# A four-layer graph kernel on one core: in the first layer the weighted sum of a group moves among the projections of the next group

## The chip, the cores and the metric

The kernel runs on one NeuronCore of one Trainium2 chip. The metric is the time that the device takes for one execution, in microseconds (us); lower is better. In this text PE is the tensor engine, DVE or VectorE the vector engine, ACT or ScalarE the activation engine, POOL the GpSimd engine, SP the engine that issues the DMAs. Each has its own queue of instructions and works through it in order; they wait for each other by semaphores.

## The reference

The input x is 64 x 128 x 256 (64 batches, 128 nodes, 256 features), adj a 128 x 128 matrix of zeros and ones. Each of four layers adds its result to x, after a layer norm and a ReLU. Cut to what matters here:

```
h = relu(layernorm(x))
q, k, v = h @ Wq.T, h @ Wk.T, h @ Wv.T            # layer 0
rel = adj.T * (q @ k^T);  rel = rel / norm(rel, axis=2)
x = x + rel @ v
h = relu(layernorm(x))
q, k, v = h @ Wq + bq, h @ Wk + bk, h @ Wv + bv   # layer 1: 8 heads
attn = softmax(q k^T / sqrt(32) + (1 - adj) * -1e9)
x = x + (attn v) @ Wo + bo
x = x + graph_attention(relu(layernorm(x)))       # layer 2
x = x + norm_adj @ (relu(layernorm(x)) @ W) + b   # layer 3
```

## The kernel before

x stays in SBUF for the whole run. The 64 batches are worked in G = 16 groups of GB = 4 batches (512 columns), one layer after the other. Nothing schedules the work: each engine's queue is written out by hand, and every hand-over is a semaphore wait, so the order in the code is the order on each engine. Most groups of a layer run in a hardware loop (`Fori`), the first and last ones are unrolled.

Matmuls in fp32r use split operands: `h_hi` is h rounded (a cast), `h_lo` is h minus `h_hi` (a subtraction), and a product is the sum of hi x hi, hi x lo and lo x hi. There is one `h_t`, one `h_hi`, `h_lo` pair and one set of PSUM banks for each purpose.

A group g of layer 0 goes through these steps; the helpers bear the names used in the text.

- Statistics of the rows of group g + 2 on VectorE (`stats`, L568 to L575), then on POOL `rstd_part` (L1103 `veps`, L1108 the power -0.5 called rstd, L1111 `nmr`), then `normalise` on ScalarE (L877, into `xn`), eight transposes on PE (`turn`, L257, banks 5 and 6), and the ReLU copy to `h_t` on ScalarE (`h_part`, L883). VectorE makes `h_hi` (`hi_part`, L580, a cast) and `h_lo` (`lo_part`, L584).
- Projections by Wq.T Wk on PE (`proj_t`, L233): eight 512-column products with `h_hi` ("high"), four with `h_lo` ("low"). ScalarE copies them to `buf_a` (L903).
- The relation product `h_t` x `buf_a` on PE (L288, float32, bank 4), masked by adj on VectorE (L639, `rel`), its split `rel_hi` on ScalarE (L908) and `rel_lo` on VectorE (L643), and its squares `rel2` on ScalarE.
- The value projections `v0(0)` and `v0(1)` on PE (L242, twelve 256-column products each, banks 2 and 3), split into `v_hi` (L895, ScalarE) and `v_lo` (L631, VectorE).
- The sums of squares on PE (L298, bank 7), copied by VectorE (L647, `nrm`), and the power -0.5 on POOL (L1136, `rnrm`).
- The weighted sum rel @ v on PE in two halves (`apply_rel`, L313, six products each, into banks 2 and 3 again), and the residual update on VectorE (L654), scaled by `rnrm`. Its semaphore is `fin0`. The value projections of the next group write the same banks, so they wait for it.

In the kernel before all of this for group g, weighted sum and update too, comes ahead of the projections of group g + 1 on PE. After group 0, PE transposes the scaled adjacency and multiplies the value bias by Wo (L321, L323), which VectorE takes over (`setup_adj`, L625, L626), ScalarE casts five staged weights (L916, L917) and POOL subtracts their low parts (L1141, L1142). VectorE's small setup ops (L610 to L619) stand before group 0's own. Layer 1 begins with k and q projections of its group 0 on PE (`project_qk`, L334), which wait for the last `fin0`; their copies (L940, L951); the scores (L363); and on VectorE, after the last update, the preparation of layer 2's weights (L667 to L670), one `stats`, and the first mask (L679).

## Time and profile before

| | |
|---|---|
| median of 3 runs | 811.26 us (809.85 to 811.79) |
| the profiled execution, its own time | 811.56 us |
| its span (first to last instruction) | 809.7 us |
| PE busy | 720.5 us (89%) |
| DVE busy | 664.1 us (82%) |
| ACT busy | 529.2 us (65%) |
| POOL busy | 502.0 us (62%) |

By stretch of the profiled execution, busy us of each engine:

| stretch, us from the span's start | PE | DVE | ACT | POOL |
|---|---|---|---|---|
| 0 to 31 (loads, setup, group 0 of layer 0) | 19.86 | 16.33 | 13.33 | 8.64 |
| 31 to 210.7 (groups 1 to 15 of layer 0) | 167.78 | 123.88 | 93.48 | 59.65 |
| 210.7 to 590 (layer 1) | 347.89 | 333.93 | 273.08 | 304.34 |
| 590 to 725 (layer 2) | 111.10 | 126.32 | 105.82 | 70.31 |
| 725 to 809.7 (layer 3) | 73.84 | 63.66 | 43.49 | 59.04 |

The span lies 1.9 us under the time of its own execution, which lies 0.3 us over the median. A busy share is an average over stages with different limits; what the change moves lies in the first two stretches and in the first microseconds of the third.

### The profile page before, as it was taken

The numbers are of one execution on the slowest core, as the hardware profiler recorded it, in microseconds if no ns is written. First come the engines' busy times: TensorE is split into PE (matmuls) and PEld (weight loads), VectorE is DVE, ScalarE is ACT, GpSimd is POOL, SyncE is SP. The second block draws the span as 40 slices with busy tenths as digits, with TensorE's granted clock in tenths as the row PEclk, the third lists the DMA queues.
The fourth block names the chain that finished last, engine by engine and source line by source line (L and its number), as shares of the span: only waits on it lengthen the run. The fifth ranks groups of instructions, "written<-read, shape, count | busy, mean of one in ns | idle before, by whom it ended". The sixth has DMA issues, their size and how long they took to land.

```text
span 809.7 us, 18967 instructions
## 1 busy us (share of the span) xinstructions
PE 720.5 (89%) x6545; PEld 641.9 (79%) x6545; DVE 664.1 (82%) x1405; ACT 529.2 (65%) x870; POOL 502.0 (62%) x480
## 2 busy tenths in 40 slices
PE   5899999999689999999999999999788888877997
PEld 4888888888577888888888888888677777667997
DVE  4666667676778999999999999999489999969884
ACT  2655545545367777777777777777478888855662
POOL 1633232323178888998888888888445555546982
PEclk9999999999979999999999999999899999999999
DMA  7441000000000000000000000000000000001333
GB/s 226 154 130 51 0 0 0 0 0 0 1 2 1 2 0 0 0 0 0 0 0 0 0 0 0 0 0 0 1 1 0 0 0 0 0 1 53 130 104 130
DMA packets 20915, 19.97 MB, mean 25 GB/s; under 512 B 1696, under 2 KB 20768, under 8 KB 20896
## 3 DMA queue, kind: packets, MB, share of 16 engines
q1 hardware_dynamic: 20896, 19.73, 7.5%
q8 instruction: 10, 0.16, 0.1%
q14 instruction: 9, 0.07, 0.0%
HBM read 11.34 MB, written 8.39 MB: 24 GB/s over the span
## 4 chain that ended last, share of the span: by engine, by line
PE 46%; issue 22%; DVE 17%; ACT 6%; POOL 6%; DMA 1%; SPq 1%; DVEq 0%; POOLq 0%; ACTq 0%
PE ps L242 15%; PE ps L334 12%; PE ps L374 6%; PE ps L363 5%; DVE h_lo L692 4%; DVE st L568 3%; PE ps L524 3%; POOL rstd L1108 2%; PE ps L387 2%; PE ps L466 2%; ACT h_t L883 2%; ACT h_hi L887 2%; DVE xs L794 2%; PE ps L257 2%; DVE xs L800 2%
## 5 line engine op out<-in xcount | busy, mean ns | idle before, releaser
L1152 POOL TENSOR_TENSOR pr<-wstage,mx 128x1024 f32<-128x1024 f32 x64 | 120.8, 1898 | 41.7 <-DVE mx L687 41.7
L1159 POOL TENSOR_TENSOR pr<-pr,rinv 128x1024 f32<-128x1024 f32 x64 | 120.1, 1899 | 7.2 <-DVE rinv L703 7.2
L877 ACT ACTIVATE xn<-xs,nmr,rstd 128x256 f32 (+1 forms) x192 | 99.3, 590 | 7.0 <-POOL nmr L1111 7.0
L679 DVE TENSOR_TENSOR wstage<-ps,maskb 128x1024 f32<-128x1024 f32 x64 | 76.2, 1212 | 21.5 <-PE ps L363 21.5
L568 DVE BATCH_NORM_STATS2 st<-xs 128x6 f32 (+1 forms) x256 | 89.4, 411 | 5.4 <-DMA xs<-in_x_dram 4.4
L1103 POOL TENSOR_TENSOR veps<-mv,eps_c 128x4 f32<-128x4 f32 x64 | 25.5, 399 | 104.7 <-DVE mv L575 104.7
L930 ACT ACTIVATE pr<-pr 128x1024 f32<-128x1024 f32 x64 | 67.7, 1060 | 21.3 <-POOL pr L1152 21.3
L925 ACT ACTIVATE pr_t<-ps 128x512 f32<-128x512 f32 x128 | 69.6, 597 | 16.4 <-PE ps L374 16.4
L687 DVE TENSOR_REDUCE mx<-wstage 128x8 f32<-128x1024 f32 x64 | 76.2, 1211 | 0.5
L696 DVE TENSOR_REDUCE sums<-pr 128x8 f32<-128x1024 f32 x64 | 75.1, 1194 | 0.0
L374 PE MATMUL ps<-ident,pr 128*128 128x128 f32 x512 | 70.0, 280 | 3.5 <-POOL pr L1159 1.9
L1136 POOL TENSOR_TENSOR rnrm<-nrm,expo 128x4 f32<-128x4 f32 x16 | 31.7, 1979 | 66.6 <-DVE nrm L647 66.6
L1108 POOL TENSOR_TENSOR rstd<-veps,expo 128x4 f32<-128x4 f32 x64 | 66.0, 1031 | 2.8 <-ACT xn L877 2.8
L374 PEld LDWEIGHTS ps<-ident,pr 128*128 128x128 f32 x512 | 56.7, 142 | 13.0 <-issue 4.1
L242 PE MATMUL ps<-v_hi,h_hi 128*128 128x256 f32 x256 | 56.3, 301 | 8.7 <-DVE xs L654 8.7
L242 PE MATMUL ps<-w_hi,h_hi 128*128 128x258 f32 (+1 forms) x192 | 40.8, 295 | 16.2 <-DVE h_lo L773 15.4
L242 PEld LDWEIGHTS ps<-v_hi,h_hi 128*128 128x128 f32 x256 | 40.0, 193 | 17.0 <-DVE xs L654 14.8
L257 PE MATMUL ps<-ident,xn 128*128 128x128 f32 x384 | 50.2, 274 | 2.5 <-DVE wstage L679 2.5
L242 PE MATMUL ps<-v_lo,h_hi 128*128 128x256 f32 x256 | 51.7, 284 | 0.0
L242 PE MATMUL ps<-v_hi,h_lo 128*128 128x256 f32 x256 | 51.7, 284 | 0.0
L242 PEld LDWEIGHTS ps<-w_hi,h_hi 128*128 128x128 f32 x192 | 30.6, 195 | 21.9 <-issue 21.9
L257 PEld LDWEIGHTS ps<-ident,xn 128*128 128x128 f32 x384 | 43.9, 142 | 2.7 <-DVE wstage L679 2.7
(154 smaller groups left out, 2047.9 us busy)
## 6 DMA issues: line engine op xcount, KB each, us to landing
xs<-in_x_dram SPq DMA_DIRECT2D x16, 512.0 KB, 3.5
out_dram<-xs SPq DMA_DIRECT2D x15, 512.0 KB, 2.9
out_dram<-xs SPq DMA_DIRECT2D x2, 256.0 KB, 2.2
wq<-in_L_gnn_Wq_dram SPq DMA_DIRECT2D x1, 256.0 KB, 3.8
wk<-in_L_gnn_Wk_dram SPq DMA_DIRECT2D x1, 256.0 KB, 4.1
wv<-in_L_gnn_Wv_dram SPq DMA_DIRECT2D x1, 256.0 KB, 4.0
w_o<-in_L_gnn_Wo_dram SPq DMA_DIRECT2D x1, 256.0 KB, 5.2
wstage<-in_L_gnn_Wq_dram SPq DMA_DIRECT2D x1, 256.0 KB, 5.4
```

The source lines that it names most:

```text
L242: m = pe.matmul(o, h[:, c, cols], w[:, c, :], start=(i == 0 and c == 0), stop=(i == 2 and c == C - 1), skip_group_check=True)
L257: m = pe.transpose(ps[:, bank + c, nodes(b)], xn[:, b, c * P:(c + 1) * P], ident[:])
L334: m = pe.matmul(ps[:, bank + f, :], w[:, c, cols], h[:, c, :], start=(i == 0 and c == 0), stop=(i == 2 and c == C - 1), skip_group_check=True)
L374: m = pe.transpose(ps[:, 4 + f, nodes(r)], pr[:, half, b2, r, f, :], ident[:])
L568: i = dve.bn_stats(st[:, b, :], xg(g, b, 1))
L679: dve.tensor_tensor(sc[:, b2], ps[:, 0:R, b2 * C * N:(b2 + 1) * C * N].rearrange("p r (f n) -> p r f n", f=C), maskb[:].unsqueeze(1).unsqu ...
L687: dve.tensor_reduce(mx[:, b2, :], sc[:, b2].rearrange("p r f n -> p (r f) n"), AX_X, ALU.max).then_inc(S("max_ready"), 1)
L696: dve.tensor_reduce(sums[:, 2 * half + b2], pr[:, half, b2].rearrange("p r f n -> p (r f) n"), AX_X, ALU.add)\
L877: i = act.activation(xn[:, b, :], xg(g, b, 1), ACT.Identity, bias=nmr[:, 0, b:b + 1], scale=rstd[:, 0, b:b + 1])
L1108: pool.tensor_tensor(rstd[:, slot], veps[:], expo[:], ALU.pow).then_inc(rstd_done, 1)
L1152: pool.tensor_tensor(pr[:, half, b2].rearrange("p r f n -> p (r f) n"), sc[:, b2].rearrange("p r f n -> p (r f) n"), bcol(mx[:, b2, :], N) ...
L1159: pool.tensor_tensor(t, t, bcol(rinv[:, 2 * half + b2, :], N), ALU.mult).then_inc(S("prob_ready"), 1)
```

## The change

In layer 0 the weighted sum and the update of group g - 1 move into group g, for all groups but the first. PE does the first half of it between the high and the low projections of group g, and the second half after the transposes of group g + 1. Then come the relation product, both halves of the value projections, and the sums of squares. The last group's weighted sum moves behind the whole q projection of layer 1's group 0; there q is done before k. VectorE, ScalarE and POOL follow the new order. VectorE's cast of the next `h_hi` now waits for both value halves, as they read the old one. Groups 0 to 3 are unrolled. The adjacency setup moves into group 3, VectorE's small setup ops into group 1, and the weight splits to groups 2, 3 and 4.

**PE, the hardware loop of layer 0.** `ps` is PSUM; `a_hi` and `o_hi`, `o_lo` are the buffers of `v_hi`, `v_lo` and of `rel_hi`, `rel_lo`. Before, in one pass of the loop:

```order
L233 MATMUL ps<-h_hi,m_hi 128x512 [waits hi_ready]
...
L233 MATMUL ps<-h_lo,m_hi 128x512 [waits lo_ready]
...
L242 MATMUL ps<-v_hi,h_hi 128x256 [waits fin0]
...
L288 MATMUL ps<-buf_a,h_t 128x128 [waits gt_ready]
...
L257 MATMUL ps<-ident,xn 128x128 [waits xn_ready]
...
L294 ISA [waits rel_lo_ready]
L313 MATMUL ps<-a_hi,o_hi 128x256 [waits v_lo_ready]
...
L298 MATMUL ps<-ones,rel 128x1 [waits rel2_ready]
...
L313 MATMUL ps<-a_hi,o_hi 128x256 [waits v_lo_ready]
```

Now:

```order
L233 MATMUL ps<-h_hi,m_hi 128x512 [waits hi_ready]
...
L317 ISA [waits rel_lo_ready]
L321 MATMUL ps<-a_hi,o_hi 128x256 [waits v_lo_ready]
...
L233 MATMUL ps<-h_lo,m_hi 128x512 [waits lo_ready]
...
L257 MATMUL ps<-ident,xn 128x128 [waits xn_ready]
...
L321 MATMUL ps<-a_hi,o_hi 128x256 [waits v_lo_ready]
...
L292 MATMUL ps<-buf_a,h_t 128x128 [waits gt_ready]
...
L242 MATMUL ps<-v_hi,h_hi 128x256 [waits fin0]
...
L305 MATMUL ps<-ones,rel 128x1 [waits rel2_ready]
```

Both halves of the weighted sum (`a_hi,o_hi`) are now those of the group before; they stand between the projections' two parts and behind the transposes. The wait for `fin0` now comes behind the relation product, which has no value half ahead of it any more.

**VectorE, the same loop.** Before:

```order
L568 BN_STATS st<-xs 128x6
...
L631 TENSOR_TENSOR a_hi<-ps,a_hi 128x512 [waits v_hi_ready]
...
L639 TENSOR_TENSOR rel<-ps,adj_n 128x512 [waits rel_done]
L643 TENSOR_TENSOR o_lo<-rel,o_hi 128x512 [waits rel_hi_ready]
...
L631 TENSOR_TENSOR a_hi<-ps,a_hi 128x512 [waits v_hi_ready]
L580 CAST h_hi<-h_t 128x1024 [waits ht_ready]
L647 COPY nrm<-ps 128x4 [waits nrm_done]
L584 TENSOR_TENSOR h_lo<-h_t,h_hi 128x1024 [waits hi_ready]
L654 ISA [waits rnrm_ready,out0_done]
L654 SCALAR_TENSOR_TENSOR xs<-ps,rnrm,xs 128x256
```

Now:

```order
L652 TENSOR_TENSOR a_hi<-ps,a_hi 128x512 [waits v_hi_ready]
L663 ISA [waits rnrm_ready,out0_done]
L663 SCALAR_TENSOR_TENSOR xs<-ps,rnrm,xs 128x256
...
L671 TENSOR_TENSOR rel<-ps,adj_n 128x512 [waits rel_done]
...
L588 BN_STATS st<-xs 128x6
...
L600 CAST h_hi<-h_t 128x1024 [waits ht_ready,v_done]
...
L652 TENSOR_TENSOR a_hi<-ps,a_hi 128x512 [waits v_hi_ready]
L680 TENSOR_TENSOR o_lo<-rel,o_hi 128x512 [waits rel_hi_ready]
L604 TENSOR_TENSOR h_lo<-h_t,h_hi 128x1024 [waits hi_ready]
L684 COPY nrm<-ps 128x4 [waits nrm_done]
```

The update (`xs`) has moved from the end of a pass to its start. The statistics stand behind the masking, and the cast to `h_hi` behind them, with `v_done` added to its wait; `h_lo` comes last but one.

**PE, from the end of layer 0 into layer 1.** Before, behind the loop:

```order
L334 MATMUL ps<-h_hi,k1_hi 128x512 [waits lo_ready,fin0,hi_ready,su_lo]
...
L334 MATMUL ps<-h_hi,q1_hi 128x512 x2
...
L334 MATMUL ps<-h_hi,k1_hi 128x512 x2
...
L334 MATMUL ps<-h_hi,q1_hi 128x512 x2
...
L363 MATMUL ps<-buf_b,buf_a 128x128 [waits k_ready,q_ready]
```

Now:

```order
L347 MATMUL ps<-h_hi,q1_hi 128x512 [waits lo_ready,hi_ready,su_lo]
...
L347 MATMUL ps<-h_hi,q1_hi 128x512 x2
...
L321 MATMUL ps<-a_hi,o_hi 128x256 [waits v_lo_ready,rel_lo_ready]
...
L321 MATMUL ps<-a_hi,o_hi 128x256 [waits v_lo_ready]
...
L347 MATMUL ps<-h_hi,k1_hi 128x512 [waits fin0]
...
L347 MATMUL ps<-h_hi,k1_hi 128x512 x2
...
L383 MATMUL ps<-buf_b,buf_a 128x128 [waits k_ready,q_ready]
```

The whole q projection now stands ahead of the last group's two halves of the weighted sum, and only the k projection waits for `fin0`.

**The diff**, cut (context left out at "..."):

```diff
@@ -272,33 +272,38 @@
             pe.wait_ge(su_dve, 1)
-            def l0(g, first):
+            def l0(g, setup=None):
+                first = isinstance(g, int) and g == 0
                 pe.wait_ge(hi_ready, g + 1)
                 proj_t(0, m_hi, m_lo, "hi")
+                if not first:
+                    apply_rel(g - 1, 0)
                 pe.wait_ge(lo_ready, g + 1)
                 proj_t(0, m_hi, m_lo, "lo").then_inc(S("g_done"), 1)
-                if first:
-                    pe.wait_ge(su_dve, 2)
-                else:
-                    pe.wait_ge(S("fin0"), g)
-                v0(0)
+                if not first:
+                    turn(g + 1, 5)
+                    apply_rel(g - 1, 1)
+                if setup:
+                    setup()
...
                 m.then_inc(S("rel_done"), 1)
+                if first:
+                    pe.wait_ge(su_dve, 2)
+                else:
+                    pe.wait_ge(S("fin0"), g)
+                v0(0)
+                if first:
+                    turn(1, 5)
                 v0(1)
-                turn(g + 1, 5)
-                pe.wait_ge(S("rel_lo_ready"), g + 1)
-                pe.wait_ge(S("v_lo_ready"), 2 * g + 1)
-                apply_rel(0)
...
                 m.then_inc(S("nrm_done"), 1)
-                pe.wait_ge(S("v_lo_ready"), 2 * g + 2)
-                apply_rel(1).then_inc(S("out0_done"), 1)
             def v0(half):
@@ -306,24 +311,32 @@
                     m = proj_n(half_bank(2, b), (h_hi, h_lo), nodes(b), v0_hi, v0_lo)
                 m.then_inc(S("v_done"), 1)
-            def apply_rel(half):
+            def apply_rel(g, half):
+                if half == 0:
+                    pe.wait_ge(S("rel_lo_ready"), g + 1)
+                pe.wait_ge(S("v_lo_ready"), 2 * g + half + 1)
...
                                       skip_group_check=True)
-                return m
-            l0(0, True)
...
+            def turn_adj():
+                pe.wait_ge(S("nrm_ready"), 3)
+                pe.wait_ge(su_dve, 3)
+                pe.transpose(ps[:, 7, 0:N], adj_s[:], ident[:])
+                for c in range(C):
+                    m = pe.matmul(ps[:, 7, D:2 * D], bv_rep[:, c, :], w_o[:, c, :], start=(c == 0), stop=(c == C - 1))
+                m.then_inc(su_pe, 1)
+            for g in range(3):
+                l0(g)
+            l0(3, turn_adj)
+            with pe.Fori(4, G) as g:
+                l0(g)
             def project_f(bank, f, w_hi, w_lo, name):
@@ -342,10 +355,17 @@
...
                 if isinstance(g, int) and g == 0:
+                    for f in range(C):
+                        project_f(0, f, q1_hi, q1_lo, "q_done")
+                    apply_rel(G - 1, 0)
+                    apply_rel(G - 1, 1)
                     pe.wait_ge(S("fin0"), G)
-                for f in range(C):
-                    project_f(2, f, k1_hi, k1_lo, "k_done")
-                    project_f(0, f, q1_hi, q1_lo, "q_done")
+                    for f in range(C):
+                        project_f(2, f, k1_hi, k1_lo, "k_done")
+                else:
+                    for f in range(C):
+                        project_f(2, f, k1_hi, k1_lo, "k_done")
+                        project_f(0, f, q1_hi, q1_lo, "q_done")
             def scores(g, half):
@@ -603,21 +623,22 @@
...
             lo_part(0)
+            stats(1, 1, x_in, 32)
             split(v0_hi[:], v0_lo[:], ps[:, 2:4, 0:D]).then_inc(su_dve, 1)
-            stats(1, 1, x_in, 32)
-            dve.wait_ge(w_in2, 16 * len(loads2))
...
-            dve.tensor_scalar(adj_s[:], adj_n[:], dis[:, 0:1], None, ALU.mult).then_inc(su_dve, 1)
+            def setup_vectors():
+                dve.wait_ge(w_in2, 16 * len(loads2))
...
+                dve.tensor_scalar(adj_s[:], adj_n[:], dis[:, 0:1], None, ALU.mult).then_inc(su_dve, 1)
             def setup_adj():
@@ -631,21 +652,9 @@
                 dve.tensor_tensor(v_lo[:, cols], ps[:, 2 + half, :], f32(v_hi[:, cols]), ALU.subtract)\
                    .then_inc(S("v_lo_ready"), 1)
-            def l0(g, stats_args, between=None):
-                if stats_args:
-                    stats(g + 2, *stats_args)
-                v_lo_part(g, 0)
-                dve.wait_ge(S("rel_done"), g + 1)
-                dve.tensor_tensor(rel[:].rearrange("p (b n) -> p b n", b=GB),
-                                  ps[:, 4, :].rearrange("p (b n) -> p b n", b=GB),
-                                  bc(adj_n[:], GB), ALU.mult).then_inc(S("rel_ready"), 1)
-                dve.wait_ge(S("rel_hi_ready"), g + 1)
-                dve.tensor_tensor(rel_lo, rel[:], f32(rel_hi), ALU.subtract).then_inc(S("rel_lo_ready"), 1)
+            def out0(g, between=None):
                 v_lo_part(g, 1)
-                hi_part(g + 1)
-                dve.wait_ge(S("nrm_done"), g + 1)
-                dve.tensor_copy(nrm[:], ps[:, 7, 0:GB]).then_inc(S("nrm_ready"), 1)
-                lo_part(g + 1)
@@ -655,11 +664,37 @@
                                                  rnrm[:, b:b + 1], xg(g, b, 1), ALU.mult, ALU.add)
                 i.then_inc(S("fin0"), 1)
-            l0(0, (2, x_in, 48), setup_adj)
...
+            def l0(g, stats_args, between=None):
+                if not (isinstance(g, int) and g == 0):
+                    out0(g - 1, between)
+                dve.wait_ge(S("rel_done"), g + 1)
+                dve.tensor_tensor(rel[:].rearrange("p (b n) -> p b n", b=GB),
+                                  ps[:, 4, :].rearrange("p (b n) -> p b n", b=GB),
+                                  bc(adj_n[:], GB), ALU.mult).then_inc(S("rel_ready"), 1)
+                stats(g + 2, *stats_args)
+                if not (isinstance(g, int) and g == 0):
+                    dve.wait_ge(S("v_done"), 2 * g + 2)
+                    hi_part(g + 1)
+                v_lo_part(g, 0)
+                dve.wait_ge(S("rel_hi_ready"), g + 1)
+                dve.tensor_tensor(rel_lo, rel[:], f32(rel_hi), ALU.subtract).then_inc(S("rel_lo_ready"), 1)
+                if not (isinstance(g, int) and g == 0):
+                    lo_part(g + 1)
+                dve.wait_ge(S("nrm_done"), g + 1)
+                dve.tensor_copy(nrm[:], ps[:, 7, 0:GB]).then_inc(S("nrm_ready"), 1)
+                if isinstance(g, int) and g == 0:
+                    hi_part(1)
+                    lo_part(1)
+            l0(0, (2, x_in, 48))
+            l0(1, (3, x_in, 64), setup_vectors)
+            l0(2, (4, x_in, 80))
+            l0(3, (5, x_in, 96), setup_adj)
+            with dve.Fori(4, G - 2) as g:
...
             l0(G - 1, (1, S("fin0"), 2))
+            out0(G - 1)
             for c in range(C):
@@ -895,29 +930,44 @@
                 act.activation(v_hi[:, 2 * half * D:2 * (half + 1) * D], ps[:, 2 + half, :], ACT.Copy)\
                    .then_inc(S("v_hi_ready"), 1)
-            def l0(g, nxt):
-                first = isinstance(g, int) and g == 0
-                if not first:
-                    normalise(g + 1, nxt)
+            def split_hi(k):
+                hi, src = (staged[k][0], wstage[:, k]) if k < len(staged) else (o1_hi, flat(w_o[:]))
+                act.activation(flat(hi[:]), src, ACT.Copy).then_inc(su_hi, 1)
+            def l0(g, nxt, parts=()):
                 act.wait_ge(S("g_done"), g + 1)
                 act.activation(buf_a[:], ps[:, 0:2, :], ACT.Copy).then_inc(S("gt_ready"), 1)
-                if first:
-                    normalise(g + 1, nxt)
-                v_hi_part(g, 0)
+                if isinstance(g, int) and g == 0:
+                    normalise(1, 1)
+                for k in parts:
+                    split_hi(k)
+                if not (isinstance(g, int) and g == 0):
+                    act.wait_ge(S("rel_done"), g + 1)
+                    h_part(g + 1, 5)
                 act.wait_ge(S("rel_ready"), g + 1)
                 act.activation(rel_hi, rel[:], ACT.Copy).then_inc(S("rel_hi_ready"), 1)
-                v_hi_part(g, 1)
                 act.activation(rel2[:], rel[:], ACT.Square).then_inc(S("rel2_ready"), 1)
-                h_part(g + 1, 5)
-            l0(0, 1)
+                v_hi_part(g, 0)
+                if isinstance(g, int) and g == 0:
+                    h_part(1, 5)
+                    v_hi_part(0, 1)
+                if nxt is not None:
+                    normalise(g + 2, nxt)
+                if not (isinstance(g, int) and g == 0):
+                    v_hi_part(g, 1)
+            l0(0, 2)
+            l0(1, 3)
             act.wait_ge(w_in2, 16 * len(loads2))
-            for i, (hi, lo) in enumerate(staged):
-                act.activation(flat(hi[:]), wstage[:, i], ACT.Copy)
-            act.activation(o1_hi[:], w_o[:], ACT.Copy).then_inc(su_hi, 1)
-            with act.Fori(1, G - 1) as g:
-                l0(g, g + 1)
-            l0(G - 1, 0)
+            l0(2, 4, (0, 1))
+            l0(3, 5, (2, 3))
+            l0(4, 6, (4,))
+            with act.Fori(5, G - 2) as g:
+                l0(g, g + 2)
+            l0(G - 2, 0)
+            l0(G - 1, None)
             def take_turned(p, j):
@@ -953,10 +1003,16 @@
             def l1(g, nxt, first=False):
-                take_k(g, 0)
-                take_q(g, 0)
-                take_k(g, 1)
-                take_q(g, 1)
+                if first:
+                    take_q(g, 0)
+                    take_q(g, 1)
+                    take_k(g, 0)
+                    take_k(g, 1)
+                else:
+                    take_k(g, 0)
+                    take_q(g, 0)
+                    take_k(g, 1)
+                    take_q(g, 1)
@@ -1135,12 +1191,21 @@
                 pool.wait_ge(S("nrm_ready"), g + 1)
                 pool.tensor_tensor(rnrm[:], nrm[:], expo[:], ALU.pow).then_inc(S("rnrm_ready"), 1)
-            l0(0)
-            pool.wait_ge(su_hi, 1)
-            for i, (hi, lo) in enumerate(staged):
-                pool.tensor_tensor(flat(lo[:]), wstage[:, i], f32(flat(hi[:])), ALU.subtract)
-            pool.tensor_tensor(o1_lo[:], w_o[:], f32(o1_hi[:]), ALU.subtract).then_inc(su_lo, 1)
-            with pool.Fori(1, G) as g:
+            def split_lo(k):
+                lo, src, hi = ((staged[k][1], wstage[:, k], staged[k][0]) if k < len(staged)
+                               else (o1_lo, flat(w_o[:]), o1_hi))
+                pool.wait_ge(su_hi, k + 1)
+                return pool.tensor_tensor(flat(lo[:]), src, f32(flat(hi[:])), ALU.subtract)
+            for g in range(6):
+                l0(g)
+                if g in (2, 3):
+                    split_lo(2 * g - 4)
+                    split_lo(2 * g - 3)
+                if g == 4:
+                    split_lo(4).then_inc(su_lo, 1)
+            with pool.Fori(6, G) as g:
                 l0(g)
```

## Rows read from the trace of the kernel before

**Rows 1.** The waits, layer 0 from 103 to 190 us: total us, times, longest.

```profile
PEld ps L242 <- DVE xs L654: 8.5, 8, 1.1
```

**Rows 2.** Timeline, one group of layer 0, PE: start, us, engine, line, op.

```profile
118.52 1.95 PE L288 MATMUL ps<-buf_a,h_t 128*128 128x128 f32 x16
...
120.22 0.49 PE L242 MATMUL ps<-v_hi,h_hi 128*128 128x256 f32 x2
...
121.74 1.03 PE L257 MATMUL ps<-ident,xn 128*128 128x128 f32 x8
...
123.55 0.95 PE L298 MATMUL ps<-ones,rel 128*128 128x1 f32 x8
...
124.36 0.49 PE L313 MATMUL ps<-a_hi,o_hi 128*128 128x256 f32 x2
...
125.15 0.63 PE L233 MATMUL ps<-h_hi,m_hi 128*128 128x512 f32 x2
...
127.03 1.10 PE L233 MATMUL ps<-h_lo,m_hi 128*128 128x512 f32 x4
...
128.75 0.51 PE L242 MATMUL ps<-v_hi,h_hi 128*128 128x256 f32 x2 [0.62 <-DVE xs L654]
```

**Rows 3.** Timeline, the same group on VectorE, ScalarE and POOL.

```profile
120.50 0.69 DVE L639 TENSOR_TENSOR rel<-ps,adj_n 128x512 f32<-128x512 f32 x1 [0.46 <-PE ps L288]
...
123.85 2.07 ACT L877 ACTIVATE xn<-xs,nmr,rstd 128x256 f32 x4
124.00 0.69 DVE L580 CAST h_hi<-h_t 128x1024 fp32r<-128x1024 f32 x1 [0.74 <-ACT h_t L883]
...
124.73 1.23 DVE L584 TENSOR_TENSOR h_lo<-h_t,h_hi 128x1024 fp32r<-128x1024 f32 x1
...
124.84 1.98 POOL L1136 TENSOR_TENSOR rnrm<-nrm,expo 128x4 f32<-128x4 f32 x1 [4.31 <-DVE nrm L647]
...
127.03 1.66 DVE L654 SCALAR_TENSOR_TENSOR xs<-ps,rnrm,xs 128x256 f32 x4 [1.08 <-POOL rnrm L1136]
128.16 1.02 ACT L903 ACTIVATE buf_a<-ps 128x1024 f32<-128x1024 f32 x1 [2.24 <-PE ps L233]
128.61 1.40 DVE L568 BATCH_NORM_STATS2 st<-xs 128x6 f32 x4
...
130.91 1.03 POOL L1108 TENSOR_TENSOR rstd<-veps,expo 128x4 f32<-128x4 f32 x1
...
132.09 0.20 POOL L1111 TENSOR_TENSOR nmr<-neg_mean,rstd 128x4 f32<-128x4 f32 x1
```

**Rows 4.** Timeline: first relation product, and the starts of groups 1 and 15.

```profile
20.74 1.95 PE L288 MATMUL ps<-buf_a,h_t 128*128 128x128 f32 x16
...
31.07 1.41 PE L233 MATMUL ps<-h_hi,m_hi 128*128 128x512 f32 x2
...
195.63 0.63 PE L233 MATMUL ps<-h_hi,m_hi 128*128 128x512 f32 x2
```

**Rows 5.** Timeline, from layer 0 into layer 1.

```profile
209.04 1.66 DVE L654 SCALAR_TENSOR_TENSOR xs<-ps,rnrm,xs 128x256 f32<-128x256 f32 x4 [0.97 <-POOL rnrm L1136]
...
210.85 1.19 PE L334 MATMUL ps<-h_hi,k_hi 128*128 128x512 f32 x2 [3.42 <-DVE xs L654]
...
220.02 2.36 DVE L679 TENSOR_TENSOR wstage<-ps,maskb 128x1024 f32<-128x1024 f32 x2 [2.53 <-PE ps L363]
```

**Rows 6.** Stretches: width, PE, PEld, DVE, ACT, POOL busy, PEclk, DMA.

```profile
31.00:33.00 2.00, 2.00 (x6) 1.57 (x5) 1.34 (x4) 1.74 (x4) 2.00 (x3) 0.54 0.81 259
210.00:213.00 3.00, 2.15 (x5) 1.80 (x6) 2.83 (x8) 0.00 (x0) 0.00 (x0) 0.56 0.00 0
```

**Rows 7.** One line's instructions in layer 1: duration ns min/median/max, starts.

```profile
L692 DVE TENSOR_TENSOR h_lo<-h_t,h_hi x16: 1226/2046/2083, 232.8 to 560.8; 128x1024 fp32r<-128x1024 f32 x16
```

**Rows 8.** Timeline, VectorE and POOL in layer 2.

```profile
662.40 1.03 POOL L1108 TENSOR_TENSOR rstd<-veps,expo 128x4 f32<-128x4 f32 x1
662.89 0.69 DVE L762 SCALAR_TENSOR_TENSOR e<-e 128x512 f32<-128x512 f32 x1
```

31 lines of the change are left out of this document (12 added, 19 removed).

## The prediction

> **What bounds the kernel now.** I read the waits of layer 0 first, then one group of it on the tensor engine, then the same group on the other engines, then the ends of the layer. All times are microseconds.
>
> The wait that ends last in a group is that of the first value projection for the residual update of the group before: 8.5 over 8 groups on PE's weight side [rows 1]. PE leaves the last projection at 127.03 plus four products (eight take 1.88, so 0.94), that is 127.97, and starts the value projections at 128.75 [rows 2]. The update itself, 1.66 long, starts at 127.03 and waits for the norms' power on POOL, 1.98, which starts only at 124.84 [rows 3]. So the chain is: sum of squares, power, update, value projection. A group lasts (195.63 - 31.07)/14 = 11.75 [rows 2, 4]. PE's pieces, by the starts in [rows 2]: relation product 1.70, two value halves of 1.52 each, transposes and first apply half 1.81, sums of squares 0.81, second apply half 0.79, projections 1.88 + 0.94: 10.97, of which some 0.1 is waiting. The pause of 0.78 is what a new order can win, at most 14 x 0.8 = 11 in the layer.
>
> **The change, part by part.**
> *Steady group.* The work is the same; its order is another. I count from the start R of the relation product, which now directly follows the second apply half. (1) That half's end releases the update. A reader on another engine starts 0.19 after PE has moved on (127.97 to ACT's 128.16), and this update started 0.21 after its releaser (126.82 to 127.03) [rows 3]; I take 0.25. (2) The update, 1.66, and 0.06 to PE (128.69 to 128.75): R+1.97. PE is free at R+1.70, so it still stands for 0.27. (3) Two value halves, 3.04, less 0.09 for the one start that falls away: R+4.92. (4) Now VectorE's split cast of the next h must wait for those products, since they read the old one: +0.19, cast 0.69, +0.1 to PE: R+5.90. PE had the sums of squares (0.81) meanwhile, done at R+5.73. (5) High projections 1.88, apply 0.79, low projections 0.94, transposes and apply 1.81: 5.42: the next R is at 11.3. That is 0.45 less than 11.75, and 14 groups give **-6.3**.
> What lies beside it: ScalarE's copy of the projections (1.02 [rows 3]) is covered by transposes and apply half (1.81 after a lead of 0.19); the low part of h follows the cast by 0.69 + 0.69 + 1.23 = 2.6 and is wanted 1.88 + 0.79 = 2.7 after PE's restart; the power, released behind it, ends by R+8.4 + 0.2 + 1.98 = 10.6, and the update wants it at 11.5. Were those covers gone, the first to be late would be the low part, with 0.1 to 0.2 in hand.
> *The second loop.* In the same group masking starts at R+1.98 (118.52 to 120.50), takes 0.69, the statistics follow, the rstd power starts 2.30 after them (128.61 to 130.91) at R+4.98, nmr ends 1.38 later at R+6.36, then the normalise of 2.07 [rows 3], and behind it on ScalarE's queue the second v_hi (at most 0.69, as a 512-column pass), then v_lo 0.69: R+9.9. The second apply half wants it at 11.3 - 0.79 = R+10.5. Half a microsecond is left.
> *Start.* The first relation product no longer has a value half ahead of it and starts where it did, at 20.74 [rows 4], since it waits for the same copy. Then 1.70, value half 1.52, transposes 0.95 (the 1.81 less an apply half and the small wait), value half 1.52, sums 0.81: 27.2; +0.2, the small copy of the norms 0.1, cast 0.69, +0.1: group 1 starts at 28.3 instead of 31.07. **-2.8**. VectorE's nine setup ops move into group 1, between its v_lo and the update; none is wider than 256 columns, and a 256-column statistics pass takes 1.40/4 = 0.35 [rows 3], so 3.1 at most. VectorE is free from 28.3 - 0.1 + 1.23 + 0.69 = 30.1 to the update at 28.3 + 5.4 + 0.25 = 33.9. Costed at nothing; past 3.8 it would hold up the update.
> *Adjacency setup* goes from the gap after group 0 into group 3, ahead of the relation product, and the update waits for it there. PE: a transpose and two 128x256 products; one of 128x128 in float32 takes 1.70/8 = 0.21, so 0.1 + 2 x 0.43 = 1.0. VectorE: two ops, each under the 0.69 of a 128x512 pass; 0.6 together. Both lie on the path: **+1.6** (bounds 1.0 and 2.4).
> *Weight splits.* Five ScalarE casts of 512 columns (under 0.7 each, where 1024 take 1.02) stand in groups 2 to 4 between its copy of the projections, done near R-0.5, and the h copy at R+2: two at most, 1.4, fit. POOL's five subtractions, two at most in a group, follow a power that ends near R-0.7; even at 2 each, as long as that power, they end by R+3.3, ahead of the statistics' ops at R+4.6. Nothing. No DMA moves; SP's queue is untouched.
> *Hand-over to layer 1.* The last group's update now has to wait: its apply halves stand behind the whole q projection, and that waits for the low part of h. From R of group 15 (which is its start + 5.4): cast at 5.11, then 0.69 + 0.69 + 0.69 + 1.23 to the low part, 8.4; q, twelve 512-column products at 1.88/8 each, 2.8; two halves 1.6; 0.2; update 1.66: 14.7, or 20.1 after the group's start. Before it was 209.04 + 1.66 - 195.63 = 15.1 [rows 4, 5]: 5.0 later. Behind the update VectorE still has the preparation of layer 2's weights and one statistics before the first mask. It then stood idle 2.53 before 220.02 [rows 5], so 5.0 - 2.5 = **+2.5** reaches the first mask, which everything in layer 1 follows. The reordered q and k and their copies end earlier than that and are hidden.
> *Clock.* PE's granted clock was 0.54 and 0.56 of full, between its levels of 1.2 and 2.4 GHz, in 31-33 and 210-213 [rows 6]: after short pauses in the first groups, and after the 3.4 of idle before 210.85 [rows 5]. The low stretches lose 2 x 0.46 = 0.9 and 3 x 0.44 = 1.3. In the kernel before the first was covered by the update's wait, and the second mostly by VectorE's preparation. Now group 1 runs on PE's own chain, and q stands ahead of the update, after a pause of 2.7. So I add 0.9 and 1.3, **+2.2**; the bounds are nothing (no low stretch) and about 1.6 + 2.8 (all of it at half).
> *Sum:* -6.3 - 2.8 + 1.6 + 2.5 + 2.2 = -2.8. From the profiled execution's 811.56 that is 808.8; the median of the runs is 0.3 below that execution, so 808.5. A measurement of this kernel tells apart about 0.3%, or 2.4.
>
> **A port between VectorE and POOL.** The same power on 128x4 takes 1.03 for rstd and 1.98 for rnrm. The latter starts while VectorE subtracts h_lo (two SBUF operands, 124.73 to 125.96) and ends 0.86 after it [rows 3]. The other way round, that h_lo subtraction takes 1.23 in layer 0 and up to 2.08 in layer 1, where POOL works on wide tiles [rows 7]. So each holds the other off. In the new order rstd (R+4.98) and the cast (R+5.11) nearly coincide. Against a long wait speaks one pair in layer 2: rstd runs from 662.40 for 1.03, and VectorE's op on e (two SBUF operands), at 662.89, takes its plain 0.69 [rows 8]. I take no cost here.
> The Trainium skill (SBUF — State Buffer, section Who interferes with whom) says that whichever of the two begins first has the shared pair for its whole instruction and the other fully blocks. Rows 7 agree with it, rows 8 do not for this power. By that rule the cast would wait for rstd's end, and the forecast would be rival C's.
>
> **The rivals.**
> A, the forecast: faster, 805 to 808.8; chance 0.55, with 808.5 for its middle cost of the clock.
> B, the gain is eaten: the steady group wins as said, but hand-over and clock take it. With both low stretches at their full 4.4 instead of 2.2, and 0.1 more at one of the four crossings of engines in each of 14 groups (1.4), it is 808.5 + 2.2 + 1.4 = 812. For it: pauses before q are certain. Against: the crossings are measured. A mild form of C belongs here too. Chance 0.28.
> C, slower: the cast waits for the rstd power. It comes 0.13 behind it by my count and would stand until R+6.01, so 0.9 longer on the chain in each group: 14 x 0.9 = 12.6, 821. If instead the cast is first, rstd ends 0.86 after it (R+6.66) and nmr falls into the next subtractions (rel_lo, h_lo): nmr comes 0.9 to 2.0 late, less the 0.5 in hand, 0.4 to 1.5 a group, 814 to 830. It decides from 0.4 a group upwards. For: rnrm and rows 7. Against: rows 8. Chance 0.17 together.
> D, the change does nothing: not so; the order of the instructions is another on four engines. Its only trace would be that PE still waits for the update as before, which needs the apply halves to be late; VectorE's operands for them are ready over 1 ahead (first half) and 0.5 ahead (second). Within B.
>
> **How the numbers follow.** 808.5 is A's. Downwards: no low clock gives 806.3, and the crossings 0.1 shorter 1.4 less, 804.9. Upwards B reaches 812 and the mild end of C 814. I give 805.0 to 813.0, leaving out the rest of C and a sliver below. Faster by over 0.3% means under 808.8, so A: 0.55; within, to 813.7: 0.28; slower 0.17.
>
> **What would show it.** Groups of layer 0 at 11.3 apart, with two short pauses on PE (before the value projections, before the projections of h) in place of one; group 1 near 28.3; a group 3 longer by 1.6; group 15's start near 188 to 190; the last update of layer 0 some 20 after it; the mask with no PE wait before it, VectorE busy up to it, near 216 to 217. Wrong, if the cast lasts more than 0.69 or rstd more than 1.03, if the second apply half waits for v_lo, or if layers 1 to 3 change their length.

## The result, and the profile after it

The changed kernel takes 803.32 us (median of 5 runs, 802.38 to 806.28), the kernel before 811.09 (5 runs beside them): the ratio is 0.9916, with a 95% interval of 0.9891 to 0.9942. That is below the forecast of 808.5 and outside its range of 805.0 to 813.0. The direction was right, the size was less than half of what came. The profiled execution of the changed kernel took 802.38.

The page of the changed kernel, its span and the busy time of each engine (us, share, instructions):

```profile
span 800.4 us, 18889 instructions
PE 714.3 (89%) x6545; PEld 640.0 (80%) x6545; DVE 662.3 (83%) x1405; ACT 527.4 (66%) x870; POOL 486.3 (61%) x480
```

The waits of layer 0 from 103 to 184 us (total, times, longest), the line that answers to [rows 1]:

```profile
PEld ps L242 <- DVE xs L663: 2.0, 8, 0.3
```

The wait of the value projections for the update is there as before, at 2.0 instead of 8.5 over 8 groups. One group on all engines (start, us, engine, line, operation; the wait before it in brackets), which answers to [rows 2, 3]:

```profile
129.08 0.73 PE L233 MATMUL ps<-h_hi,m_hi 128*128 128x512 f32 x2
...
131.06 0.40 PE L321 MATMUL ps<-a_hi,o_hi 128*128 128x256 f32 x2
...
131.75 1.10 PE L233 MATMUL ps<-h_lo,m_hi 128*128 128x512 f32 x4
...
132.69 1.04 PE L257 MATMUL ps<-ident,xn 128*128 128x128 f32 x8
...
133.49 0.48 PE L321 MATMUL ps<-a_hi,o_hi 128*128 128x256 f32 x2
...
134.27 1.95 PE L292 MATMUL ps<-buf_a,h_t 128*128 128x128 f32 x16
134.58 1.66 DVE L663 SCALAR_TENSOR_TENSOR xs<-ps,rnrm,xs 128x256 f32 x4 [1.71 <-PE ps L321]
...
136.29 0.51 PE L242 MATMUL ps<-v_hi,h_hi 128*128 128x256 f32 x2
...
139.16 1.03 POOL L1164 TENSOR_TENSOR rstd<-veps,expo 128x4 f32<-128x4 f32 x1
139.24 0.95 PE L305 MATMUL ps<-ones,rel 128*128 128x1 f32 x8
139.44 0.69 DVE L600 CAST h_hi<-h_t 128x1024 fp32r<-128x1024 f32 x1 [0.71 <-PE ps L242]
```

With R = 134.27: the update starts at R+0.31, the value halves at R+2.02, the sums of squares at R+4.97, the cast at R+5.17, and the next group's first projection at 140.19, R+5.92. Groups start 11.08 to 11.11 apart in the loop (11.00 between groups 1, 2 and 3 and before group 15) instead of 11.75. The rstd power and the cast overlap, and both keep their plain length; the cast ends 0.06 before the power would.

The hand-over to layer 1, which answers to [rows 5]: q, the released update, k, VectorE's last statistics, and the first mask:

```profile
197.88 0.71 PE L347 MATMUL ps<-h_hi,q_hi 128*128 128x512 f32 x2 [2.42 <-DVE h_lo L604]
...
202.39 1.66 DVE L663 SCALAR_TENSOR_TENSOR xs<-ps,rnrm,xs 128x256 f32<-128x256 f32 x4 [3.98 <-PE ps L321]
...
204.10 0.73 PE L347 MATMUL ps<-h_hi,k_hi 128*128 128x512 f32 x2 [1.75 <-DVE xs L663]
...
208.89 1.40 DVE L588 BATCH_NORM_STATS2 st<-xs 128x6 f32<-128x256 f32 x4
...
210.75 2.32 DVE L714 TENSOR_TENSOR wstage<-ps,maskb 128x1024 f32<-128x1024 f32 x2
```

The mask has no wait in front of it: VectorE runs through from the update. It comes at 210.75 instead of 220.02, 9.27 earlier, and the span is 9.3 shorter. So the whole gain stands at the end of layer 0, and layers 1 to 3 keep their length (589.7 and 589.6 lie behind the mask). It divides like this (starts from [rows 4, 5] and from the changed kernel's timeline; its group 1 starts at 27.96, group 15 at 184.46, and group 3 takes 12.56 where its neighbours take 11.00 and 11.14):

| part | forecast | measured |
|---|---|---|
| start (first projection of group 1) | -2.8 | 27.96 - 31.07 = -3.1 |
| 14 groups, without the adjacency setup | -6.3 | (156.50 - 1.5) - 164.56 = -9.6 |
| adjacency setup in group 3 | +1.6 | 12.56 - 11.08 = +1.5 |
| hand-over: group 15 to the first mask | +2.5 | 26.29 - 24.39 = +1.9 |
| clock | +2.2 | 0 |
| sum | -2.8 | -9.3 |

Of the clock: stretches of the changed kernel's trace (busy time of PE, PEld, DVE, ACT, POOL, then PE's granted clock and DMA), where [rows 6] had 0.56 in q and k:

```profile
198.00:200.00 2.00, 2.00 (x9) 1.63 (x10) 0.41 (x1) 0.37 (x1) 0.90 (x1) 1.00 0.00 0
...
210.00:212.00 2.00, 0.00 (x0) 0.00 (x0) 1.90 (x8) 0.00 (x0) 1.02 (x3) 0.55 0.00 0
212.00:214.00 2.00, 0.87 (x4) 0.87 (x5) 2.00 (x2) 0.00 (x0) 0.55 (x2) 0.50 0.00 0
```

q runs at the full 2.4 GHz, and the low stretch comes only when PE is waiting for the first mask. In the kernel before, the low stretch of [rows 6] lay on the path to the mask. Six products of its k projection start at 210.85 [rows 5], and what follows them is

```profile
213.54 0.72 PE L334 MATMUL ps<-h_hi,q_hi 128*128 128x512 f32 x2
```

which is 2.69 later; in the changed kernel six products of k take 1.52 (204.10 to 205.62). That is 1.2 lost to the clock, and VectorE then stood idle 2.53 for PE before the mask [rows 5]. So about 1.2 of the 9.3 comes from the place of one low stretch in the kernel before, and not from the order of the work; it stands in the hand-over's row, which by this estimate would cost some 3.1 with the full clock in both. One trace of the kernel before can't say how often its executions have that stretch there.

### The profile page after: what moved, and what is told of

The parts are those of the page before. It is cut to its first block, busy times and chain, and to the rows that moved or that the text cites. A ratio compares the mean times of both kernels' runs of the same rounds, so it can differ in the third digit from the quotient of the medians.

```text
span 800.4 us, 18889 instructions
## 1 busy us (share of the span) xinstructions
PE 714.3 (89%) x6545; PEld 640.0 (80%) x6545; DVE 662.3 (83%) x1405; ACT 527.4 (66%) x870; POOL 486.3 (61%) x480
## 4 chain that ended last, share of the span: by engine, by line
PE 66%; DVE 18%; ACT 6%; issue 5%; POOL 2%; DVEq 1%; DMA 1%; SPq 0%; POOLq 0%; ACTq 0%
PE ps L242 21%; PE ps L347 11%; PE ps L233 6%; PE ps L394 6%; PE ps L383 5%; PE ps L257 4%; DVE h_lo L727 4%; PE ps L321 3%; PE ps L544 2%; DVE st L588 2%; PE ps L486 2%; ACT h_t L918 2%; PE ps L407 2%; ACT h_hi L922 2%; DVE xs L829 2%
## 5 line engine op out<-in xcount | busy, mean ns | idle before, releaser
L918 ACT ACTIVATE h_t<-ps 128x1024 f32<-128x1024 f32 x33 | 33.9, 1027 | 45.6 <-PE ps L292 34.0
L663 DVE SCALAR_TENSOR_TENSOR xs<-ps,rnrm,xs 128x256 f32 (+1 forms) x64 | 26.5, 478 | 28.0 <-PE ps L321 28.0
```

## The experiments

Theory 1 is that layer 0 won on the chain "update, value halves, cast, projections", that the first mask gives some back because the last update stands behind q, and that the forecast failed in sizes. The rivals put the gain into the spread setup, into a lucky placement of the clock's low stretches, or look for the cost at the port that VectorE and POOL share. Twelve runs followed, eleven edits and the changed kernel once more, in three sets of four, each set beside the kernel before (811.04, 811.9 and 811.33). A total can't tell 1 us here: eleven executions of the changed kernel, in two sets, lie between 802.27 and 806.38, and the long ones have the lower mean clock (802.27 and 802.85 at 0.983; 805.98 to 806.38 at 0.975). So I read each edit in its profiled execution, by the starts of the groups and of the first mask, and the totals beside it.

### Is the cast on the chain? (e5)

```diff
                     dve.wait_ge(S("v_done"), 2 * g + 2)
+                    dve.tensor_copy(w2junk[:], w2x[:, 0, 0:D])
                     hi_part(g + 1)
```

> One more VectorE op, a copy of 128x256 float32 in SBUF, stands directly ahead of the cast of h in groups 1 to 15 (its result is not used). Theory 1 (the cast lies on the group's chain: value products, cast, high projections): each group longer by the whole length of the copy (estimate 0.2 to 0.35, as a statistics pass of 256 columns takes 0.35), 15 times, so group 15 starts 3 to 5 later, the first mask too, total +3 to +5 (806.5 to 808.5). Rival (the cast has slack, and a group is bound by TensorE's own work or by the second update wait): group starts as in the changed kernel within 0.5 over all, total 803.3. A second rival (the pair of VectorE and GpSimd decides: the later cast now meets the rstd power at another moment): the cast or the power longer than 0.69 and 1.03, group longer by more than the copy.

Timeline of VectorE and POOL in one group:

```profile
115.74 1.22 POOL L1165 TENSOR_TENSOR rstd<-veps,expo 128x4 f32<-128x4 f32 x1
116.03 0.29 DVE L677 COPY w2junk<-w2x 128x256 f32<-128x256 f32 x1 [0.72 <-PE ps L242]
116.24 0.69 DVE L600 CAST h_hi<-h_t 128x1024 fp32r<-128x1024 f32 x1
```

The copy puts the cast off by 0.21, and the groups are 11.27 to 11.32 apart, 0.2 more; from group 1 to 15 it is 159.41 instead of 156.50, or 0.21 in each of 14 groups. The total is 806.49, 2 to 3 above the changed kernel. What stands ahead of the cast passes to the period in full: theory 1. The copy is 0.29 long, but the cast starts 0.21 behind its start; what counts is the distance of the starts, and it is at the lower end of my estimate. Of the second rival one sign is there: the rstd power takes 1.22 instead of 1.03. It would have ended inside the cast, which runs to 116.93, and ends 0.03 after it. The group doesn't pay for it, as it is longer by the copy's distance alone, and the cast keeps its 0.69.

### Does the spread setup bring anything? (e3)

```diff
+            setup_vectors()
             l0(0, (2, x_in, 48))
-            l0(1, (3, x_in, 64), setup_vectors)
+            l0(1, (3, x_in, 64))
...
-            l0(2, 4, (0, 1))
-            l0(3, 5, (2, 3))
-            l0(4, 6, (4,))
...
```

> The second part of the change undone: VectorE's nine setup ops stand again in one lump ahead of layer 0's groups, and the five weight splits in one lump after group 0 on ScalarE and on GpSimd. Theory 1 (the spreading brings next to nothing; the groups' order brings it): group 1 later by at most 0.5, group 2 or 3 later by up to 1 as ScalarE's lump of 2.9 stands ahead of its copies, steady groups 11.1 as before, total +0.8 (0 to 1.5) to the changed kernel. Rival (a good part of the 9.2 won comes from the spread setup): first mask later than 210.75 by 3 or more, total 806 or more.

Groups 1 to 15 take 156.43, with the spread setup 156.50: it brings nothing in the steady groups, as it was costed. Group 1 starts at 26.37, 11.56 after group 0, where the changed kernel takes 13.11; the reason is the clock, as e8 and e10, with the spread setup and the full clock there, take 11.56 and 11.58 too. Stretches of this trace:

```profile
16.00:18.00 2.00, 1.84 (x8) 1.13 (x7) 1.90 (x10) 0.12 (x1) 0.14 (x1) 1.00 0.84 300
18.00:20.00 2.00, 1.05 (x9) 1.05 (x10) 1.93 (x8) 1.20 (x2) 1.86 (x5) 1.00 0.09 9
...
196.00:198.00 2.00, 1.77 (x4) 1.49 (x5) 0.75 (x3) 0.00 (x0) 1.01 (x1) 0.50 0.00 0
198.00:200.00 2.00, 2.00 (x8) 1.55 (x7) 0.00 (x0) 0.69 (x1) 0.00 (x0) 0.71 0.00 0
```

The changed kernel has 0.50 and 0.74 from 16 to 20. Here the clock is full there and falls in q instead, and the first mask comes 27.62 after group 15's start instead of 26.29: 1.33 later. That is the 1.3 that I had added for q. The total of 801.32 (801.13 to 805.40) is no more than the changed kernel's, so the expected +0.8 did not come, nor the up to 1 that group 2 or 3 was to be later: groups 1 to 3 are 11.07 and 11.00 apart.

### The hand-over as before (e1), and the weight preparation early (e2)

Cut to the apply halves; the order of k and q is the old one again too:

```diff
...
+            apply_rel(G - 1, 0)
+            apply_rel(G - 1, 1)
             pe.wait_ge(su_lo, 1)
             project_qk(0)
...
```

> Only the hand-over of layer 0 to layer 1 is as in the kernel before: both apply halves of the last group stand ahead of the q and k projections, which alternate again. Theory 1 (the 16 groups won their time on the chain update, value halves, cast, projections; the hand-over gives 1.9 of it back because the last update waits behind q): group starts as in the changed kernel (11.00 and 11.1 apart, group 15 at 184.5), the last update of layer 0 ends about 1.6 to 2 earlier than 204.05, and since VectorE is busy without a break from it to the first mask, the first mask comes at about 209.1 instead of 210.75; total about 1.6 less than the changed kernel, 801.5 median. Rival (TensorE's clock falls into its low level while it waits for the low part of h and the projections run slower, or q and k late hold the mask): first mask at 210.75 or later, total the same or more.

The groups are as in the changed kernel (group 15 at 184.35), and the update is earlier, at 200.04, but not the mask: 211.26, and PE is what it waits for. Stretches of this trace:

```profile
198.00:200.00 2.00, 1.85 (x7) 1.35 (x6) 0.30 (x1) 0.00 (x0) 0.79 (x1) 0.52 0.00 0
...
204.00:206.00 2.00, 2.00 (x6) 1.54 (x6) 1.83 (x6) 0.33 (x1) 0.00 (x0) 0.50 0.00 0
```

Two low stretches fell into the applies and the projections and took back what the order gave. Of its four runs, this one took 802.99 at a mean clock of 0.979, and two at 0.985 took 799.39 and 799.63. The rival's place for the loss was right in this execution, and the median of 801.31 is theory 1's number; the experiment alone decides nothing.

```diff
-            l0(2, (4, x_in, 80))
+            l0(2, (4, x_in, 80), lambda: prep2(0))
...
-            l0(G - 2, (0, S("fin0"), 1))
-            l0(G - 1, (1, S("fin0"), 2))
+            l0(G - 2, (0, S("fin0"), 1), lambda: prep2(1))
+            l0(G - 1, (1, S("fin0"), 2), prep2_end)
...
```

> The preparation of layer 2's weights on VectorE, in the changed kernel between layer 0's last update and the first mask, is put into groups 2, 14 and 15 of layer 0, ahead of the update there. Theory 1 (the first mask waits for VectorE's own work alone): the first mask comes about 1.4 earlier, near 209.3, and from there TensorE's scores bound it; group starts unchanged, since VectorE has over 2 of slack between the second low part of v and the update. Rival (the mask is bound by TensorE, or the added ops hold up the updates): mask at 210.5 or later, or groups 3, 15 longer by 0.5 or more. Total 801.9 by theory 1, 803.3 by the rival.

The mask comes at 209.91, 25.08 after group 15's start, 1.21 sooner than the changed kernel's 26.29, and now waits for PE's scores. Groups 2 and 14 are 0.15 longer. At the mask it is as theory 1 says. But the total of 803.85 is no less than the changed kernel's, and the trace shows where the gain goes. The first mask of layer 1's second group is at 232.73 in the changed kernel; here it is

```profile
233.46 2.36 DVE L717 TENSOR_TENSOR wstage<-ps,maskb 128x1024 f32<-128x1024 f32 x2 [1.48 <-PE ps L383]
```

PE's granted clock from 224 to 226 is 0.52 here and 1.00 in the changed kernel. So a mask that is 0.84 earlier is 0.73 later one group on and 0.22 later after two (255.14 against 254.92). One more low stretch lies under PE's work there; that it alone takes the gain is argued, not shown.

### Putting the fixed costs into a pause (e6, e7, e8)

e6 moves the adjacency setup behind the last group, with its products in another PSUM bank; e7 puts the last apply halves ahead of q, with e2's preparation; e8 is both.

```diff
...
-            for g in range(3):
+            for g in range(4):
                 l0(g)
-            l0(3, turn_adj)
             with pe.Fori(4, G) as g:
                 l0(g)
+            turn_adj()
...
```

> The adjacency setup (transpose, two products on TensorE; two ops on VectorE) leaves group 3 and stands in the pause that TensorE has between the last group's sums of squares and q, and on VectorE ahead of the last update, where it stands idle. Theory 1 (in group 3 both parts lie on the chain and cost 1.5; in the pause they are hidden): group 3 to 4 takes 11.1 instead of 12.56, every later group is 1.5 earlier, the first mask at 209.3 in an execution whose clock is as in the changed kernel's profile; total 1.5 less. Rival (the transpose in the pause delays q, so that it is only moved): mask at 210.3 or later.

Group 3 takes 11.00, and the mask comes 26.28 after group 15, as in the changed kernel (26.29): both parts of the setup are hidden. The mask is at 208.29, of which 0.9 is an earlier start and 1.5 the edit. The total is 801.59.

```diff
                 pe.wait_ge(hi_ready, g + G + 1)
+                if isinstance(g, int) and g == 0:
+                    apply_rel(G - 1, 0)
+                    apply_rel(G - 1, 1)
                 pe.wait_ge(lo_ready, g + G + 1)
                 if isinstance(g, int) and g == 0:
                     for f in range(C):
                         project_f(0, f, q1_hi, q1_lo, "q_done")
-                    apply_rel(G - 1, 0)
-                    apply_rel(G - 1, 1)
                     pe.wait_ge(S("fin0"), G)
...
```

> Hand-over of layer 0 to layer 1 in a third order: both apply halves directly after the last group (in the pause before the low part of h is ready), then q, then the wait for the last update, then k; layer 2's weight preparation is in groups 2, 14 and 15 as in e2. Theory 1 (the last update is late only because it stands behind q, and the first mask then waits for VectorE): update starts near 198.5 instead of 202.39, q from 198.3, k from 201.1, k's copy 204.6, first mask near 206.0 and bound by TensorE, 4.7 before the changed kernel; total near 798 to 799. With a low stretch of the clock in the applies and q, as e1's profile had, up to 3 later: 209. Rival (a wait that I don't see holds the mask near 210.7; or what comes earlier there is lost in the first group of layer 1, which then waits for its own chain): mask early, but the total not under 801.5.

The update starts 15.44 after group 15 instead of 17.93, but the clock is low again in q (0.60 and 0.55 from 200 to 204), and the mask comes 24.54 after group 15, at 209.94. The total is 802.65, so the edit alone did not reach the 798 to 799 that I expected. Its rival fits: the mask is 0.81 earlier than in the changed kernel, but that of layer 1's second group comes at 233.57, 0.84 later (0.33 later a group on), with the clock at 0.57 from 224 to 226.

> e6 and e7 together: the adjacency setup in the pause after the last group's sums of squares, ahead of the apply halves, VectorE's part of it behind the last update. Theory 1: both gains add: groups all 11.1, group 15 at 183.0, first mask near 204.5 with the clock high, up to 207.5 with a low stretch; total near 797, ratio to before 0.982 to 0.985. Rival (the pause is too short for the 1.0 of transposes and products together with the applies): mask at 205.5 to 206, so that only a part of e6's 1.5 is added.

Timeline of e8's hand-over:

```profile
194.00 0.48 PE L321 MATMUL ps<-a_hi,o_hi 128*128 128x256 f32 x2 [0.36 <-DVE o_lo L689]
...
195.61 0.51 PE L321 MATMUL ps<-a_hi,o_hi 128*128 128x256 f32 x2 [0.67 <-DVE a_hi L661]
...
196.43 0.63 PE L346 MATMUL ps<-h_hi,q_hi 128*128 128x512 f32 x2
196.63 1.66 DVE L672 SCALAR_TENSOR_TENSOR xs<-ps,rnrm,xs 128x256 f32<-128x256 f32 x4 [1.07 <-PE ps L321]
...
204.28 2.36 DVE L718 TENSOR_TENSOR wstage<-ps,maskb 128x1024 f32<-128x1024 f32 x2 [3.55 <-PE ps L383]
```

With q at the full clock the mask comes 22.96 after group 15, 3.33 sooner than in the changed kernel. The total is 798.49 (797.85 to 799.13); its ratio to before is 0.984 (0.9826 to 0.9854). It does not reach 797, since 591.5 lie behind the mask where the changed kernel has 589.6. The loss is in the first groups of layer 1, as in e2: the mask of its second group comes at 228.54, 4.19 before the changed kernel's (4.71 a group on), where the first was 6.47 before it, and the clock is 0.50 from 206 to 214 and again from 220 to 222. Why a low stretch follows there is open.

### The changed kernel again (e0)

> The changed kernel once more, unchanged, beside the others on the same chip. Theory 1 (the order of layer 0 gives 9 to 9.5 wherever the clock's low stretches fall; these move an execution by up to 3 or 4): median 802.5 to 805, first mask 9 earlier than in before, group distance 11.1. Of the clock: if the low stretch at 15.8 to 19.2 or the one at 210 lies elsewhere in this profile, starts shift with it: group 1 at 26.4 instead of 27.96 without the first. Rival (the changed kernel's profile was a lucky one, and its groups are often longer): group distance over 11.3.

804.26 (802.27 to 806.38), ratio 0.9914 (0.9896 to 0.9931). Groups are 11.07 to 11.12 apart, the mask comes 26.31 after group 15, and group 1 starts at 28.39, with the clock at 0.54 from 16 to 18. The gain repeats, and the rival of a lucky profile falls: the low stretches are where they were, but the 9.6 of the groups lies between group 1 and group 15, where neither trace of the changed kernel has one.

### The two waits that were left (e9), and all of it (e10)

```diff
+                    apply_rel(g - 1, 1)
                     turn(g + 1, 5)
-                    apply_rel(g - 1, 1)
...
+                if not (isinstance(g, int) and g == 0):
+                    v_hi_part(g, 1)
                 if nxt is not None:
                     normalise(g + 2, nxt)
-                if not (isinstance(g, int) and g == 0):
-                    v_hi_part(g, 1)
```

> Steady group alone: ScalarE writes the second v_hi before its normalise, and TensorE does the second apply half before the transposes of the next group, so that the update is released 0.8 earlier against the relation product. Theory 1 (two waits are left on TensorE in a group of 11.08: 0.27 to 0.32 for the update, 0.1 for the cast; the rest is its own work): update starts about 0.5 before the relation product instead of 0.31 after it and ends before it does, so the first wait goes and each group takes 10.8; group 1 to 15 3.8 to 4.4 shorter in all, total 3.5 to 4 below the changed kernel. Rival (VectorE or the statistics chain sets the pace by now, or the normalise, now 0.6 later, makes the transposes late): group distance 11.0 or more.

Timeline of e9:

```profile
131.82 1.66 DVE L663 SCALAR_TENSOR_TENSOR xs<-ps,rnrm,xs 128x256 f32 x4 [1.68 <-PE ps L321]
132.39 1.95 PE L292 MATMUL ps<-buf_a,h_t 128*128 128x128 f32 x16
134.09 0.49 PE L242 MATMUL ps<-v_hi,h_hi 128*128 128x256 f32 x2
...
137.22 0.69 DVE L600 CAST h_hi<-h_t 128x1024 fp32r<-128x1024 f32 x1 [0.37 <-PE ps L242]
137.28 1.52 POOL L1164 TENSOR_TENSOR rstd<-veps,expo 128x4 f32<-128x4 f32 x1
```

The update ends (133.48) before the relation product does, the value halves follow it at R+1.70 with no wait, and groups are 10.77 to 10.78 apart: 0.32 less, as theory 1 has it. The rstd power, now begun 0.06 after the cast, takes 1.52, which the group doesn't pay for. The total is 799.19 (798.01 to 802.16).

e10 takes e8 and e9 together and, in the last group, puts the second v_lo ahead of the low part of h:

```diff
+                if isinstance(g, int) and g == G - 1:
+                    v_lo_part(g, 1)
                 if not (isinstance(g, int) and g == 0):
                     lo_part(g + 1)
```

> e8 (adjacency setup and apply halves in the pause before q, weight preparation early) with e9's steady group, and the last group's second v_lo ahead of the low part of h, so that the second apply half no longer waits 0.66 there. Theory 1: groups 10.8, group 15 at 178 (with no low stretch at the start 177), mask 22.2 after group 15's start, near 200; total 798.5 - 4.0 - 0.8 = 793.7. Rival (what comes early into layer 1 is lost again in low stretches of the clock, which have followed the hand-over in each profile): mask at 200, total over 796.

The first mask, by the timeline:

```profile
199.20 2.36 DVE L721 TENSOR_TENSOR wstage<-ps,maskb 128x1024 f32<-128x1024 f32 x2 [2.78 <-PE ps L383]
```

Group 15 starts at 177.06, and the mask comes 22.14 after it, where 22.2 was expected. The total is 790.71 us (789.81 to 791.56), ratio 0.9747 (0.9734 to 0.9760): the fastest of all, 2.5% under the kernel before. That is 3 less than I expected; 0.8 of it is the mask at 199.2, and behind the mask it has 588.6 where e8 has 591.5, with a mean clock of 0.989 where the others have 0.972 to 0.985. Why the clock stays up more here is open.

### The shared port, measured (e4, e4b)

e4 copies the norms before the low part of h, as the kernel before did.

```diff
+                dve.wait_ge(S("nrm_done"), g + 1)
+                dve.tensor_copy(nrm[:], ps[:, 7, 0:GB]).then_inc(S("nrm_ready"), 1)
                 if not (isinstance(g, int) and g == 0):
                     lo_part(g + 1)
-                dve.wait_ge(S("nrm_done"), g + 1)
-                dve.tensor_copy(nrm[:], ps[:, 7, 0:GB]).then_inc(S("nrm_ready"), 1)
...
```

> VectorE copies the norms before the low part of h instead of after it, as in the kernel before, so that GpSimd's power on the norms runs beside that subtraction (two operands in SBUF) again. If the pair of engines holds each other off, as rows 3 had it: the power takes about 1.98 again instead of 1.01, or the subtraction more than 1.22; it has 2 to spare, so group distance 11.1. If the length has another cause (the data, the moment after the wait): 1.0 as in the changed kernel.

```profile
131.31 1.22 DVE L604 TENSOR_TENSOR h_lo<-h_t,h_hi 128x1024 fp32r<-128x1024 f32 x1
131.48 1.92 POOL L1192 TENSOR_TENSOR rnrm<-nrm,expo 128x4 f32<-128x4 f32 x1 [0.95 <-DVE nrm L682]
```

The power takes 1.92 again and ends 0.87 after the subtraction, as in [rows 3]; the groups stay at 11.10 to 11.13. (Its one run, 807.29, had a mean clock of 0.975.) e4b puts POOL's rstd steps behind the second value half:

```diff
             def l0(g):
+                if not (isinstance(g, int) and g == 0):
+                    pool.wait_ge(S("v_done"), 2 * g + 2)
                 rstd_part(g + 2, xn_ready, g + 2)
```

> GpSimd waits for the second value half before the rstd steps, so that the rstd power starts 0.3 to 0.4 after the cast of h instead of 0.28 before it and runs beside the casts' end and the subtractions behind it. Rival C's second form measured: rstd then ends 0.86 or more after the subtractions hold it off (1.98 instead of 1.03), nmr comes 1.4 to 2.4 later, normalise and with it the transposes (and second v_lo) late: group distance 11.5 to 12.5, total +6 to +20 to the changed kernel. If the power is held off only by some of VectorE's operations, or by none: nmr 0.6 to 0.7 later, group distance 11.1 to 11.3.

```profile
127.83 0.68 DVE L652 TENSOR_TENSOR a_hi<-ps,a_hi 128x512 fp32r<-128x512 f32 x1
128.12 1.02 POOL L1164 TENSOR_TENSOR rstd<-veps,expo 128x4 f32<-128x4 f32 x1
...
129.03 1.22 DVE L604 TENSOR_TENSOR h_lo<-h_t,h_hi 128x1024 fp32r<-128x1024 f32 x1
...
129.29 1.01 POOL L1167 TENSOR_TENSOR nmr<-neg_mean,rstd 128x4 f32<-128x4 f32 x1
...
132.56 1.09 PE L257 MATMUL ps<-ident,xn 128*128 128x128 f32 x8 [0.82 <-ACT xn L912]
...
139.75 0.69 DVE L600 CAST h_hi<-h_t 128x1024 fp32r<-128x1024 f32 x1 [0.71 <-PE ps L242]
139.88 0.62 POOL L1159 TENSOR_TENSOR veps<-mv,eps_c 128x4 f32<-128x4 f32 x1 [8.47 <-PE ps L242]
```

The power was not held off here, where it began inside the v_lo subtraction, which reads PSUM. But veps, which begins inside the cast, ends 0.06 after it (0.62 instead of 0.20), and nmr, which begins inside the h_lo subtraction, ends 0.05 after that (1.01 instead of 0.20). Normalise and the transposes come late, groups are 12.42 to 12.56 apart from group 4 on, and the total is 823.13 (821.29 to 824.39), ratio 1.0137 (1.0117 to 1.0157). The expected mechanism hit another instruction than I had named, and the price is in rival C's range. Not all of it is the port's: measured from the start of the cast, nmr ends 3.08 behind it (127.22 to 130.30) instead of 1.09 (139.44 to 140.53). Of these 1.99, the two holds are 0.42 and 0.81; the rest is the wait that the edit itself adds.

## Why the prediction failed in size

**The bound and the chain: right.** The wait of the value projections for the update was what the new order could win, and e5 shows the new chain by its other end, the cast. To R+5.92 each step came within 0.06 of its forecast (R+0.25, 1.97, 4.92, 5.11 and 5.90 against 0.31, 2.02, 4.97, 5.17 and 5.92).

**The step that failed: "High projections 1.88, apply 0.79, low projections 0.94, transposes and apply 1.81: 5.42".** It measures 140.19 - 129.08 = 11.11 less 5.92, that is 5.19. The first three pieces are 1.98, 0.69 and 0.94, 3.61 as forecast. The last is 0.80 + 0.78 = 1.58: the 1.81 from [rows 2] had a pause in it. In the kernel before, the split `rel_lo` and the weight load of that apply half are

```profile
121.89 0.69 DVE L643 TENSOR_TENSOR o_lo<-rel,o_hi 128x512 fp32r<-128x512 f32 x1 [0.70 <-ACT o_hi L908]
...
122.72 0.30 PEld L313 LDWEIGHTS ps<-a_hi,o_hi 128*128 128x128 f32 x2 [0.18 <-issue]
```

The profile gives no releaser ("issue"), but the program has the wait for `rel_lo` there, and in groups 1 to 15 this load starts 0.13 to 0.14 after `rel_lo` ends (here 122.59 to 122.72), while the last weight load of the transposes ends 0.18 to 0.21 before it. So it was a dependency of the old order. In the new one the operand is ready at 130.22 (129.54 + 0.68) and wanted at 131.06, and the pause is gone. I had said "some 0.1 is waiting" and then left it in. 0.23 in each of 14 groups is 3.2, half of the miss of 6.5.

**The clock term, +2.2: not in the profiled executions of the changed kernel.** No low stretch fell into group 1 or q there (e0 likewise). Its 1.3 for q is the right price where one does: 1.33 in e3. Its 0.9 for group 1 appeared in no trace; the low stretch at the start lay before group 1 already. The term should have stood in the range, not in the middle. The changed kernel's own executions span 4 us, and their medians, 803.32 and 804.26, lie 1 to 2 above the profiled 802.38, so some of the term may be there on average; no trace shows it. What the step also had wrong is the kernel before: it took the low stretch at 210 to 213 [rows 6] as mostly covered by VectorE's preparation, but the mask waited for PE there, and 1.2 of it was on the path.

**The hand-over, +2.5: mechanism right, 1.9 measured (with that 1.2 in favour of the new order).** The update starts 17.93 after group 15, where 18.4 was forecast; the shorter piece above is 0.2 of that. That the mask is bound by VectorE was right, as e2's 1.21 shows. **The start, -2.8,** gave 3.1; **adjacency, +1.6,** gave 1.5, and e6 shows that all of it was avoidable. **Splits and vectors at nothing:** right (e3).

**Rival C** did not occur: cast 0.69 and rstd 1.03 side by side. By the Trainium skill (SBUF — State Buffer, section Who interferes with whom), when VectorE runs in a 2-port mode, whichever issues first has the shared pair for its whole instruction and the other is blocked. e4b's veps agrees: it ends 0.06 after the cast. The power that begins first does not hold the cast, which starts 0.28 into it, 0.50 in e5, and keeps its 0.69; there the measurement decides. **Rival B's** direction for the clock is what e1 and e7 met.

## What to carry to other kernels

A piece taken as the distance between two starts contains its pauses; before it is put into a new order, look at every bracketed wait in it, "issue" too, and find what it waited for: what the new order has ready earlier drops out. Times the number of groups, 0.23 became the largest error. Work that is needed only later (here a transpose and weight preparation) belongs in a pause that the new order itself opens: e6 won 1.5 in layer 0, and e8 came to 798.49 against 804.26, at the place that I had booked as a cost. Look past the point where the gain appears, too: e2, e7 and e8 gave 1.1 to 1.8 of it back in the first two groups of layer 1. Where low stretches of the clock move from execution to execution, price them, keep them in the range, and compare edits by stage starts at equal clock.

## What the runs showed of the hardware

- GpSimd's power on 128x4 takes 1.03 alone. If it begins inside a VectorE cast or subtraction of SBUF operands, it ends 0.86 to 0.89 after that instruction's end: 1.98 [rows 3], 1.92 in e4, 1.52 in e9, where it starts 0.06 after the cast. If it begins first, 0.28 ahead of the cast, it takes 1.03, since the cast is over before it; 0.50 ahead in e5, it ends 0.03 after the cast and takes 1.22. If it begins inside a subtraction with one operand in PSUM, it takes 1.02 (e4b). Where the power begins first, the cast keeps its 0.69.
- GpSimd's wide instructions do hold VectorE. In layer 1 of the kernel before, one of 1.89 begins 0.89 ahead of the h_lo subtraction at 297.93, and that ends 1.08 after it, after 2.08 instead of 1.23 [rows 7]. An operation of VectorE that starts 0.49 into the power keeps its 0.69 [rows 8]. Small GpSimd operations of 0.20 that begin inside the cast or the h_lo subtraction end 0.05 to 0.06 after it, up to 0.8 late (e4b).
- The low stretches of PE's clock are not tied to one place. Group 0 to group 1 takes 13.11 with one and 11.56 without, by the same instructions; group 15 to the mask 26.3 without one in q, 27.4 (e9) to 29.0 (e4b) with, in the same order of the hand-over. Neither of the two places had one in e8 and e10, both had one in e1, e4, e4b, e7 and e9. What decides it is open.
